# Four graph layers on eight cores: weights' columns and broadcasts made by TensorE, one-operation leaky relu, joined product and row sum

### What is the reference?

```python
# layer 0
q, k, v = h @ Wq.T + bq, h @ Wk.T + bk, h @ Wv.T + bv
w = adj * exp(q @ k.T);  x = x + (w / rowsum(w)) @ v
# layer 1
Xw = h @ Wv1 + bv1;  sj, si = Xw @ aw[:256], Xw @ aw[256:]
al = adj * exp(leaky_relu(sj[None, :] + si[:, None] + ab, 0.2))
t = al / (rowsum(al) + 1e-12)
x = x + relu(h @ Wk0 + bk0 + t @ h @ Wk1 + bk1 + t @ t @ h @ Wk2 + bk2)
# layer 2
Wh = h @ W;  e = leaky_relu(Wh @ a[:256] + (Wh @ a[256:]).T, 0.2)
x = x + elu(softmax(where(adj > 0.5, e, -9e15), axis=1) @ Wh)
# layer 3
q, k, v = h @ Wqk_q.T, h @ Wqk_k.T, h @ Wv3.T
x = x + softmax(rowsum(q @ k.T / 8 * adj), axis=nodes) * v
```

### Which lines change?

The value bias, which was loaded to 128 partitions, is loaded as one row, and a matmul with ones spreads it. The sums `W @ a` of layers 1 and 2 are made by eight small matmuls each from transposed weights, which a new load of 256 KB for each layer brings; the 512 KB load of attention rows and the 256 KB load of `Wv1` are gone. The leaky relu of layer 1 was the product of `exp(0.2 z)` and `exp(0.8 relu(z))`; it is now ScalarE's Prelu followed by one exponential. The leaky relu of layer 2 moves from VectorE to ScalarE's Prelu, before the mask is added; adding the mask and taking the minimum are one VectorE operation. GpSimd's product of `adj` with an exponential goes into the VectorE operation that also makes the row sum. All five engine queues have a new order, the loads too, and most PSUM tiles lie in other banks.

```diff
+            def do_load_wt(v):
+                last = sync.dma_start(w_turned[:, v], turned_in[:, v])
...
-                last = sync.dma_start(value_row[:, :], value_bias_in.partition_broadcast(P))
+                last = sync.dma_start(value_row[0:1, :], value_bias_in)
...
-            do_load_x(0)
-            do_load_setup0()
+            do_load_wt(1)
+            do_load_setup(0)
+            do_load_x(0)
+            do_load_value_row()
+            do_load_setup(1)
             do_load_x(1)
-            do_load_adjT(3)
-            do_load_setup1()
-            do_load_w0()
-            do_load_ab()
-            do_load_value_row()
+            do_load_adj(3)
+            sync.wait_ge(s_constants, 1)
+            do_load_ab()
+            do_load_w0()
+            do_load_x(2)
+            do_load_x(3)
+            do_load_wt(0)
...
+            def do_value_rows():
+                last = pe.matmul(vbias[:, 0:D], ones_r[0:1, :].bitcast(F32), value_row[0:1, :], start=True, stop=True)
...
+            def do_attention1():
+                for m in range(C):
+                    for c in range(C):
+                        last = pe.matmul(attention1[:, m, 0:2], w_turned[:, 0, c, P * m:P * (m + 1)],
+                                         w_setup[:, c, S_A1:S_A1 + 2], start=(m == 0 and c == 0), stop=(m == C - 1 and c == C - 1), skip_group_check=True)
...
-                    last = vec.scalar_tensor_tensor(row_terms[:, 0 + v], w_value1[:, 0, :], 1.0, attention_rows[:, 0 + v], ALU.mult, ALU.mult,
-                                                    accum_out=w_all[:, 0, HOP2 + D + v:HOP2 + D + v + 1])
...
-                last = act.activation(relu1[:, p, j], sjrow(p)[:, j], ACT.Relu, bias=hop2_cols[:, p, 0, j:j + 1])
...
-                last = act.activation(exp1s[:, p, j], sjrow(p)[:, j], ACT.Exp, bias=si_slope[:, p, j:j + 1], scale=SLOPE)
...
+                last = act.activation(leaky1[:, p, j], sjrow(p)[:, j], ACT.Prelu, bias=hop2_cols[:, p, 0, j:j + 1], alpha=SLOPE)
...
-                last = pool.tensor_tensor(exp1s[:, p], exp1s[:, p], adj[:, p], ALU.mult)
...
-                last = vec.scalar_tensor_tensor(alpha[:, p, j], relu1[:, p, j], 1.0, exp1s[:, p, j], ALU.mult, ALU.mult,
-                                                accum_out=rowsum1[:, p, j:j + 1])
+                last = vec.tensor_tensor_reduce(alpha[:, p, j], leaky1[:, p, j], adj[:, p, j], 1.0, ROWSUM_EPS, ALU.mult, ALU.add,
+                                                rowsum1[:, p, j:j + 1])
...
-                last = vec.scalar_tensor_tensor(att2[:, p, j], wh1row(p)[:, j], cols2[:, p, 1, j:j + 1], penalty[:, p, j], ALU.add, ALU.add)
...
-                last = vec.scalar_tensor_tensor(att2[:, p], att2[:, p], SLOPE, att2[:, p], ALU.mult, ALU.max)
...
-                last = vec.tensor_reduce(negmax2[:, p], att2[:, p], AX.X, ALU.max, negate=True)
...
+                last = act.activation(att2[:, p, j], wh1row(p)[:, j], ACT.Prelu, bias=cols2[:, p, 1, j:j + 1], alpha=SLOPE)
...
+                last = vec.tensor_tensor_reduce(att2[:, p, j], att2[:, p, j], penalty[:, p, j], -1.0, NO_MIN, ALU.add, ALU.min,
+                                                negmax2[:, p, j:j + 1])
```

More of the change, by code:

```diff
@@ L27 @@
 WH, VQK, W_COLS = 1284, 1542, 1926
-S_WK, S_WQ, S_BQ, S_BK, S_A1, S_BV1, S_COLS = 0, 256, 512, 513, 514, 516, 517
-WARM = 8
+S_WK, S_WQ, S_BQ, S_BK, S_A1, S_BV1, S_A2, S_COLS = 0, 256, 512, 513, 514, 516, 517, 519
+WARM_BANK = 0
 KQW_BANK = 0
[L35 to L57, removed]
+SMALL0_BANK = 2
+VBIAS_BANK = 2
+COLS1_BANK = 4
+COLS2_BANK = 4
+TURN0_BANK = (3, 2, 2, 6)
+TURN1_BANK = (3, 2, 3, 4)
+TURN2_BANK = (3, 2, 7, 1)
+TURN3_BANK = (6, 1, 5, None)
+KEYQ_BANK = (0, 0, 6, 3)
+SCORE0_BANK = (0, 0, 6, 7)
+SJROW_BANK = (3, 2, 3, 7)
+TRANST_BANK = (5, 2, 7, 3)
+WH1ROW_BANK = (7, 6, 4, 0)
+W3ROW_BANK = (4, 3, 2, None)
+ADJK_BANK = (4, 7, 2, None)
+MIX2_BANK = (3, 3, 6, 6)
+VAL0_BANK = (5, 4, 4, 0)
+MIX0_BANK = (4, 2, 2, 2)
+HOP2_BANK = (4, 4, 2, 2)
+HOP10_BANK = (0, 6, 4, 0)
+WH_BANK = (6, 2, 6, 0)
+VQK_BANK = (2, 0, 6, 0)
+QK_BANK = (None, None, None, 4)
+TURN3F_BANK = (None, None, None, 4)
+ADJKF_BANK = (None, None, None, 3)
+W3ROWF_BANK = (None, None, None, 3)
 def accumulate(pe, out, terms, start=False, stop=False, seeded=False):
@@ L175, in graph_layers_kernel @@
[L175 to L180, removed]
+        vbias = psum[:, VBIAS_BANK]
+        attention1 = psum[:, COLS1_BANK, 0:2 * C].rearrange("p (m v) -> p m v", m=C)
+        attention2 = psum[:, COLS2_BANK, 0:2 * C].rearrange("p (m v) -> p m v", m=C)
+        turn0 = by_half(TURN0_BANK)
@@ new lines, in graph_layers_kernel @@
+        turn1 = by_half(TURN1_BANK)
+        turn2 = by_half(TURN2_BANK)
+        turn3 = by_half(TURN3_BANK)
+        keyq = by_half(KEYQ_BANK)
+        score0 = by_rows(SCORE0_BANK, N)
+        sjrow = by_rows(SJROW_BANK, N)
+        transT = by_rows(TRANST_BANK, N)
+        wh1row = by_rows(WH1ROW_BANK, N)
+        w3row = by_rows(W3ROW_BANK, N)
+        adjk = by_rows(ADJK_BANK, ATT)
+        mix2 = by_bank(MIX2_BANK, D)
+        val0 = by_bank(VAL0_BANK)
+        mix0 = by_bank(MIX0_BANK)
@@ L181, in graph_layers_kernel @@
+        hop2 = by_bank(HOP2_BANK)
+        hop10 = by_bank(HOP10_BANK)
+        wh = by_bank(WH_BANK)
+        vqk = by_bank(VQK_BANK)
+        qk = by_bank(QK_BANK)
+        turn3f = by_bank(TURN3F_BANK)
+        adjkf = by_bank(ADJKF_BANK)
+        w3rowf = by_bank(W3ROWF_BANK)
+        s_load_x = [sem(f"load_x_{i}") for i in range(4)]
+        s_load_setup = [sem(f"load_setup_{i}") for i in range(2)]
         s_load_w0 = sem("load_w0")
@@ L183, in graph_layers_kernel @@
         s_load_w2 = sem("load_w2")
+        s_load_wt = [sem(f"load_wt_{i}") for i in range(2)]
+        s_load_hops = [sem(f"load_hops_{i}") for i in range(2)]
+        s_load_value_row = sem("load_value_row")
         s_load_ab = sem("load_ab")
[L185 to L189, removed]
@@ L201, in graph_layers_kernel @@
-        s_hop_bias_copy = sem("hop_bias_copy")
+        s_load_adjT = [sem(f"load_adjT_{i}") for i in range(4)]
+        s_load_adj = [sem(f"load_adj_{i}") for i in range(4)]
+        s_store = sem("store")
+        s_pool_constants = sem("pool_constants")
+        s_rstd0 = sem("rstd0")
+        s_norm0_1 = sem("norm0_1")
+        s_att0 = sem("att0")
+        s_att0_rest = sem("att0_rest")
+        s_rstd1 = sem("rstd1")
+        s_norm1 = sem("norm1")
+        s_trans = sem("trans")
+        s_norm2p = sem("norm2p")
@@ new lines, in graph_layers_kernel @@
+        s_rstd2 = sem("rstd2")
+        s_norm3p = sem("norm3p")
+        s_rstd3 = sem("rstd3")
+        s_att2 = sem("att2")
+        s_out = sem("out")
+        s_weights_upper = sem("weights_upper")
+        s_negmean0 = sem("negmean0")
+        s_hi0 = sem("hi0")
+        s_h0 = sem("h0")
+        s_keyq_out = sem("keyq_out")
+        s_kbias = sem("kbias")
+        s_val0_out = sem("val0_out")
+        s_exp0 = sem("exp0")
+        s_att0_up = sem("att0_up")
+        s_negmean1 = sem("negmean1")
@@ new lines, in graph_layers_kernel @@
+        s_hi1 = sem("hi1")
+        s_hop2_cols = sem("hop2_cols")
+        s_leaky1 = sem("leaky1")
+        s_exp1 = sem("exp1")
+        s_transT_up = sem("transT_up")
+        s_hop1_up = sem("hop1_up")
+        s_negtotal2 = sem("negtotal2")
+        s_square2 = sem("square2")
+        s_negtotal3 = sem("negtotal3")
+        s_square3 = sem("square3")
+        s_hi2 = sem("hi2")
+        s_wh_cols = sem("wh_cols")
+        s_leaky2 = sem("leaky2")
+        s_exp2 = sem("exp2")
+        s_elu_exp = sem("elu_exp")
@@ new lines, in graph_layers_kernel @@
+        s_hi3 = sem("hi3")
+        s_qk_out = sem("qk_out")
+        s_exp3 = sem("exp3")
+        s_expcol3 = sem("expcol3")
+        s_scaled3 = sem("scaled3")
+        s_hi3f = sem("hi3f")
+        s_qk_alone = sem("qk_alone")
+        s_exp3f = sem("exp3f")
+        s_expcol3f = sem("expcol3f")
+        s_small_products = sem("small_products")
+        s_key_query_weights = sem("key_query_weights")
+        s_turn0 = sem("turn0")
+        s_keyq_lo = sem("keyq_lo")
+        s_val0_lo = sem("val0_lo")
@@ new lines, in graph_layers_kernel @@
+        s_score0 = sem("score0")
+        s_mix0 = sem("mix0")
+        s_turn1 = sem("turn1")
+        s_hop2_lo = sem("hop2_lo")
+        s_sjrow = sem("sjrow")
+        s_transT = sem("transT")
+        s_hop1_t = sem("hop1_t")
+        s_hop0_t = sem("hop0_t")
+        s_turn2 = sem("turn2")
+        s_wh_lo = sem("wh_lo")
+        s_wh1row = sem("wh1row")
+        s_mix2 = sem("mix2")
+        s_turn3 = sem("turn3")
+        s_vqk_lo = sem("vqk_lo")
+        s_adjk = sem("adjk")
+        s_w3row = sem("w3row")
@@ L881, in _ @@
             do_hi0(0)
+            act.wait_ge(s_aggr0, 4)
+            do_negmean0(1)
+            act.wait_ge(s_small_products, 5)
+            do_upper_attention2()
+            act.wait_ge(s_lo0, 1)
+            do_h0(0)
```

(288 more changed lines are left out.)

1726 lines of the change are left out of this document (793 added, 933 removed).

### Where does the old version spend its time?

The page is one execution under the profiler, slowest core; times in us unless marked ns, Lnnn a source line. Parts: engine busy times, 40 slices in busy tenths (PEclk is TensorE's granted clock), DMA queues, the critical chain, the costliest instruction groups (busy, mean ns, idle before and its releaser), DMA issues.

```text
span 98.7 us, 1802 instructions; the slowest of 8 cores (96.2 to 98.7 us)
## 1 busy us (share of the span) xinstructions
PE 85.6 (87%) x566; PEld 77.9 (79%) x566; DVE 74.7 (76%) x278; ACT 63.6 (64%) x209; POOL 51.8 (52%) x80
## 2 busy tenths in 40 slices
PE   5946918996999869999999999999999989999830
PEld 4525918995999749989999899998998967899620
DVE  2414079999699998695497568786999899947790
ACT  5000606384796468663644968958699999997830
POOL 3134057639999573975623964735033655264400
PEclk9997555699999999999999999999999999999997
DMA  2997799886000000000000000000000000003044
GB/s 57 241 227 90 141 304 360 183 289 251 0 0 0 0 3 0 7 0 0 3 0 0 0 0 7 0 0 3 0 0 0 7 0 3 0 0 106 0 152 167
DMA packets 4581, 6.42 MB, mean 65 GB/s; under 512 B 598, under 2 KB 3036, under 8 KB 4572
## 3 DMA queue, kind: packets, MB, share of 16 engines
q1 hardware_dynamic: 4572, 6.31, 23.8%
HBM read 5.26 MB, written 1.05 MB: 64 GB/s over the span
## 4 chain that ended last, share of the span: by engine, by line
PE 54%; DVE 17%; DMA 9%; ACT 8%; POOL 4%; SPq 3%; issue 2%; DVEq 0%; POOLq 0%; ACTq 0%
PE psum L64 32%; DMA value_row<-value_bias_in 9%; PE psum L1100 6%; DVE row_terms L1671 2%; ACT exp1s L807 2%; PE psum L1161 2%; PE psum L1175 2%; POOL normed L465 2%; PE psum L1228 2%; DVE normed L1741 2%; PE psum L1134 2%; DVE x L1898 2%; ACT h L800 1%; PE psum L1168 1%; DVE w_lo L1689 1%
## 5 line engine op out<-in xcount | busy, mean ns | idle before, releaser
L64 PE MATMUL psum<-w_hi,h_hi 128*128 128x258 f32 (+4 forms) x84 | 26.1, 329 | 0.2 <-DVE x L1898 0.2
L64 PE MATMUL psum<-w_lo,h_hi 128*128 128x258 f32 (+4 forms) x84 | 24.7, 311 | 0.0
L64 PE MATMUL psum<-w_hi,h_lo 128*128 128x258 f32 (+4 forms) x84 | 18.5, 319 | 0.1
L64 PEld LDWEIGHTS psum<-w_hi,h_hi 128*128 128x128 f32 x84 | 16.1, 192 | 1.0 <-ACT h_hi L830 0.4
L64 PEld LDWEIGHTS psum<-w_lo,h_hi 128*128 128x128 f32 x84 | 15.9, 190 | 0.5
L64 PEld LDWEIGHTS psum<-w_hi,h_lo 128*128 128x128 f32 x84 | 12.8, 189 | 0.6 <-DVE h_lo L1862 0.4
L472 POOL TENSOR_TENSOR x<-x,value_bias 128x512 f32<-128x512 f32 x4 | 6.6, 1654 | 3.4 <-DVE value_bias L1665 3.4
L1134 PE MATMUL psum<-ident,normed 128*128 128x128 f32 x16 | 3.6, 353 | 3.5 <-DVE normed L1741 2.5
L459 POOL TENSOR_TENSOR rstd<-vareps,minus_half 128x2 f32<-128x2 f32 x4 | 2.8, 700 | 6.9 <-DVE vareps L1735 6.9
L1723 DVE BATCH_NORM_STATS2 stats<-x 128x6 f32<-128x256 f32 x8 | 3.0, 414 | 4.4 <-DMA x<-x_in 4.4
L530 POOL TENSOR_SCALAR exp1s<-exp1s,suminv 128x128 f32<-128x128 f32 x8 | 3.0, 381 | 5.9 <-DVE suminv L1892 5.9
(11 more groups left out here) (193 smaller groups left out, 287.6 us busy)
## 6 DMA issues: line engine op xcount, KB each, us to landing
x<-x_in SPq DMA_DIRECT2D x4, 256.0 KB, 5.7
y_out<-y SPq DMA_DIRECT2D x8, 128.0 KB, 1.8
w_all<-weights_in SPq DMA_DIRECT2D x1, 770.0 KB, 9.2
w_all<-weights_in SPq DMA_DIRECT2D x1, 642.0 KB, 10.0
w_setup<-setup_in SPq DMA_DIRECT2D x2, 258.5 KB, 4.6
adjT<-adjT_in SPq DMA_DIRECT2D x4, 128.0 KB, 8.7
adj<-adj_in SPq DMA_DIRECT2D x4, 128.0 KB, 7.1
attention_rows<-attention_in SPq DMA_DIRECT2D x1, 512.0 KB, 8.5
```

What stands on the lines that cost most here:

```text
L64: last = pe.matmul(out, a, b, start=(start and n == 0), stop=(stop and n == len(steps) - 1), skip_group_check=seeded)
```

### What were the times without the change?

| | |
|---|---|
| median of three runs | 101.47 us |
| span of the profiled execution, slowest core | 98.7 us (cores 96.2 to 98.7) |
| TensorE busy | 85.6 us, 87% |
| VectorE busy | 74.7 us, 76% |
| ScalarE busy | 63.6 us, 64% |
| GpSimd busy | 51.8 us, 52% |
| moved by DMA | 6.42 MB |

### What happened to the run time?

Change in run time: +7.0%.

The changed kernel took 108.87 us (median of 4 runs, 108.48 to 109.14), the kernel before 101.75 us beside it. The ratio is 1.070, 95% interval 1.065 to 1.075. The forecast was 96.1 us. Times in this document are medians of all runs of a kernel; ratios compare fast runs alone, without those in which one die lagged the other at a lower clock or which took over 1.5% longer than the fastest.

What follows compares the result with a forecast made beforehand. No single bound: a load first, TensorE nearly always busy from about 16 us, VectorE between 26 and 36 us. Start 2.7, clock 1.2, VectorE's stretch 0.9 and later 0.6 sum to 5.4 us: 101.47 to 96.1 us, range 93.3 to 99.2.

Steps and rivals of the forecast that it cites:

- VectorE's full stretch from 26 to 36 us: From 26 to 36 us: the eight column sums leave VectorE, returning about 0.9 us of the 0.98 us TensorE lacked.
- The start: 2.7 us expected: Before the large products: the bias row wait goes, less extra load and small products, leaving 2.7 us gained.
- the wait for the broadcast bias row: At the start: TensorE's 4.37 us wait for VectorE goes, as one row is loaded and TensorE spreads it.
- The 1.0 us for the extra load: At the start: 256 KB of turned weights ahead of the first x cost about 1.0 us at 262 GB/s.
- the 0.5 us for the small products: Attention columns need about 0.95 us for each of two layers, one where TensorE has work; 0.5 us taken off.
- The clock: 1.2 us expected: After the initial idle stretch: a shorter gap may keep TensorE's clock higher; half of 2.4 us counted, 1.2 us.
- The later stages: 0.6 us expected: Later: leaky relu and row maximum shrink to one joined pass, ScalarE loses an exponential; only 0.6 us reaches the end.
- The rival named in the prediction: On ScalarE: some eight extra table loads eat the gain, ending near 104 us; any slower result had chance 0.05.

### Why was the prediction wrong?

**Main cause of the measured 7.1 us.** VectorE's new order puts four penalties, a rest of biases and the rest of the hop weights ahead of the fourth pair's normalisation, for which TensorE's new order waits before it mixes the first pair. On the slowest core TensorE waited 3.75 us, and then ran 5.9 us at a granted clock of 0.50, the lower of its two levels. With those six steps moved behind, and nothing else changed, the kernel took 104.67 us for 108.87 us: 4.2 us of 7.1 us. With the first x also loaded ahead of the turned weights and layer 2's small products placed later, it took 102.27 us, so VectorE's order and the order of the start together hold 6.6 us of it.

**The term that was not there.** The forecast summed durations that the change removes or adds, and took the new order as neutral. It read VectorE's full stretch from 26 to 36 us as 0.9 us to win, since the column sums leave it. They did leave, but work that nothing needed yet was put there, ahead of what TensorE needs; in the changed kernel it ran from 24.69 to 30.41 us, 5.7 us. That is the step that failed: the new order of VectorE's list was put at nothing, without a reason. The two kernels' lists show the order, and the row of 10.00 us busy out of 10 said that whatever comes first there decides when TensorE goes on.

**The size of that work.** One penalty of 256 elements took 1.89 us beside a GpSimd operation of 2.58 us, and 0.26 to 0.28 us in the kernel before. With GpSimd's two rests of weights moved away and VectorE's order untouched, it took 0.81 us and the kernel 106.73 us, 2.1 us less. The Trainium skill, SBUF — State Buffer, section Who interferes with whom, says of VectorE in its two-port modes, which an operation of the penalty's kind (`tensor_scalar`) can enter, that whichever of VectorE and GpSimd issues first gets their shared ports for the whole instruction and the other "fully blocks". The trace agrees: the long penalties start behind the GpSimd operation that they run beside, and end within 0.2 us of its end.

**The start: 2.7 us expected.** That the wait for the broadcast bias row goes was right, but its 4.37 us on TensorE was read from one core: of the other seven cores of that run, six waited 1.2 to 2.6 us for the same step and one not at all. The 1.0 us for the extra load was too small, as the first x reached VectorE at 6.67 us and not 3.73 us. So was the 0.5 us for the small products: they ran ahead of the first large one at TensorE's lower pace, eight of them in 1.71 us, not 0.95 us. The first large product started at 14.1 us by the median of the cores, for 15.1 us in the kernel before: 1.0 us for 2.7 us. With x loaded first and layer 2's products later it started at 11.0 to 11.8 us on every core of the traced run. That kernel took 107.15 us by the median of five runs, 1.7 us less, and 105.18 us in the traced one; TensorE then waited 3.5 to 3.9 us at the same place.

**The clock: 1.2 us expected.** It went the other way. Nearly all cores still ran the first large product at the lower pace, and a second stretch at 0.50 came behind the new hole and cost 2.9 us on the slowest core.

**The later stages: 0.6 us expected.** From the first mixing of layer 0 to the last transpose of layer 3 the median core took 68.5 us for 67.4 us before. On the slowest core about 2.6 us of it are the half clock just told; the rest is about 1.5 us shorter than before, in part because the new order does more ahead of the mixing. From 40 to 70 us TensorE was busy all but 0.1 us in both kernels, so less work on VectorE bought nothing there, and whether the 0.6 us came is not shown. With layer 2's leaky relu, mask and maximum put back on VectorE, graph by graph, the kernel took 112.29 us, 3.4 us more, so the new operations of layer 2 are no part of the loss.

**The rival named in the prediction**, table loads between the leaky relu and the exponential, did not happen: there is one table load in the trace.

**What stays open.** With VectorE's order and the start both mended the kernel can't be told from the one before (ratio 1.010, interval 0.999 to 1.022) and is not 5 us faster, though it starts its large products over 3 us earlier by the median. Its first mixing starts no earlier (25.2 us for 24.8 us), as more work now stands ahead of it, and from there it takes 1.1 us more: on a core at full clock 0.5 us more work of TensorE and 0.6 us more idle time. In that stretch it waits 1.2 us for layer 1's normalisation where the six steps now stand (0.89 us before), and ScalarE was full from 70 to 80 us (9.98 of 10). What each is worth was not measured. The new order put into the kernel before, without the rest of the biases and with TensorE's own order as it was, cost only 1.2 us: the hole came, of 2.05 to 3.13 us by core, but the clock fell behind it on two cores of eight, for about 3 us. So the 4.2 us are this order in this kernel, not a price of the order as such.

### What carries over to other kernels?

Where a change also reorders an engine's list, read what now stands ahead of each step that the busiest engine waits for, in any stretch where the engine that feeds it is full, and price that before the durations that the change removes. Work that nothing needs yet belongs behind the next step that something waits for. Price VectorE's steps by what GpSimd runs beside them, not by their duration alone, and add to a hole in TensorE the half clock that can follow it. Read a wait that is to go on all cores, not only on the slowest.

### What did the runs show of the hardware?

- A VectorE operation of two elements to a partition took 1.24 us when it started 0.06 us behind a GpSimd addition of 1.28 us, in the last microseconds of the changed kernel, where it lies on the chain that ended last. The same group had a mean of 269 ns before:

```profile
99.99 1.28 POOL L489 TENSOR_TENSOR y<-y,x 128x512 f32<-128x512 f32 x1 [1.70 <-ACT y L766]
100.05 1.24 DVE L1846 TENSOR_TENSOR colrstd<-expcol,rstd 128x2 f32<-128x2 f32 x1
```

- The granted clock in the records is not always TensorE's pace. On the slowest core of the changed kernel the row of 15 to 20 us says 1.00, with 25 matmuls in it; a core of the same run with the record at 0.60 did 30, and the kernel before at 0.51 did 25. Its matmuls of 256 columns started 0.21 us apart there, and 0.12 us apart at 24 us.
- The length of a hole in TensorE did not by itself decide whether the clock fell. With GpSimd's two rests of weights moved later, holes of 1.91 to 2.31 us were followed on all eight cores by five microseconds at a mean of 0.66 to 0.70. In the kernel before with VectorE's new order, six cores kept 1.00 behind holes of 2.05 to 2.89 us, and two fell behind 2.90 and 3.13 us.
- The same program starts at different paces on the eight cores of one run. The first large product of the changed kernel started at 11.8 us on the fastest core and at 15.1 us on the slowest, and their spans were 102.0 and 106.7 us.
